# Reordering GpSimd's scatters and row normalisation, and VectorE's opening, in an attention and mixture-of-experts kernel

## The chip, the cores and the metric

The kernel runs on one core of a Trainium2 chip. The metric is the device time of one execution in microseconds (us); a lower time is better.

## What is computed

32 sequences of 112 tokens with 512 channels pass through one block: layer norm, causal cross attention with 16 heads against a latent context (its first 112 rows are all that the mask leaves), a residual; then layer norm again, a router that picks two of eight experts for each token, the experts' gated products, a shared gated product, and a second residual.

```python
x = x + xattn(layernorm(x), ctx_512, Wq, Wkv_expand, Wout)
n = layernorm(x)
router = n @ gate_w.T;  probs = softmax(router);  top_p, top_i = top_k(probs, 2)
y = sum over the two chosen e of top_p * ((silu(n @ fc1[e].T) * (n @ fc2[e].T)) @ proj[e].T)
y = y + sigmoid(n @ shared_gate.T) * ((silu(n @ s1.T) * (n @ s2.T)) @ shared_proj.T)
x = x + y
```

## The kernel before

**Number format.** Each large product is made of three passes: every operand is split into a high part (fp32r, made on ScalarE, or on GpSimd for some) and the rest (made on VectorE), and TensorE (PE) adds high*high, high*low and low*high (`product`, L818 to L825).

**Three stages.** Stage A (to about 430 us) is attention, router and the lists of tokens of each expert. Stage C (to about 1050 us) runs the experts over 63 tiles of 128 gathered rows. Stage B runs the shared product for the rest of the tokens and adds the routed rows. The last part of stage A already carries the first block of the shared product ("chunks", groups 8 and 9), so that TensorE has work while routing ends.

**Stage A** is a software pipeline over steps t = 4g + j, with g a group of four sequences and j the place in it. In step t TensorE does, in this order: the value product of sequence t, mask and scores of t (L933 to L943), the transposes of the probabilities of t-1 (L952), the transposes of the inverse softmax sums of t-1 (L960), the attention output of t-1 (L971), the transposes of the normalised rows of t-3 (L980, `normT`), the output projection of t-2, the router of t-3 (L1009), then queries of the next group and keys. In groups 8 and 9 the projection comes ahead of `normT`. ScalarE does the 16 exponentials of step t (L1247), with the copy of the transposed inverse sums in the middle of them (L1225), and the copies out of PSUM. VectorE does the reciprocal of the sums (`rinv`, L1672), the row maxima (L1679) and `minus_max` (L1681), the residual, the statistics of both layer norms, and the routing choices.

**Order of the work.** Each engine has its own program, written out by hand, and takes its instructions in that order; semaphores carry the dependences. The list of PSUM banks and turns is at L45 to L58.

**GpSimd (POOL) in stage A** (`body`, L1456 to L1491). In each step t it does, in this order:
- the *spread* of the inverse sums of t-1 (`rinv_wide`, L1464), for which TensorE waits ahead of L960;
- in steps j = 0 and j = 2 the split of half a group's context (L1426, L1428), which the keys wait for;
- `scaled_root(t + 1)` (L1415, L1417): the inverse root of the first layer norm, which `minus_max` of t+1 needs;
- from group 3 to group 8, *scatters*: indirect DMAs that write token numbers into the experts' lists (L1435), eight a group, three in j = 0, three in j = 1 and two in j = 2. In j = 0 `move_ids` (L1444) comes first;
- the *rows*: inverse root of the second layer norm of sequence t-2 (L1415, L1417) and its normalised rows (`xn`, L1486), which `normT` transposes on TensorE in step t+1 and SyncE (SP) stores.

**SyncE** issues the loads in program order (L571 to L584 at the beginning): the query weights (`WEIGHTS[1]`, 1 MB), context, `xT` of two sequences, the key and value weights (`WEIGHTS[0]`, 512 KB), `x` of sequence 0, and so on. From `xT` of sequence 4 on a load waits for a buffer's split. The store of rows in step t waits for `xn2_ready` (L626).

**The beginning.** The layer norm's mean is folded into the query weights: TensorE multiplies the raw query weights by a matrix of 1/512 (`weight_means`, L834 to L839), VectorE subtracts the result (`centre`, L1575 to L1579) from each half of the columns, ScalarE and VectorE split the halves. VectorE's order is `x_lo(0)`, `x_lo(1)`, `weights_lo(0)` (key and value weights), `centre(0)`, `centre(1)`, `weights_lo(1)`, `weights_lo(2)`, masks, `stats1(0)`, `x_lo(2)`, `x_lo(3)`, `weights_lo(3)`, `x_lo(4)` to `x_lo(7)`, and then the row maxima of step 0 (L1611 to L1624, L1679). ScalarE's order is at L1178 to L1193.

## Time and profile before

| what | value |
|---|---|
| median of 3 runs | 1514.06 us (1513.85 to 1518.33) |
| the profiled execution, its own time | 1515.46 us |
| its span in the trace | 1513.7 us |
| mean granted TensorE clock | 0.995 of full speed |
| busy: TensorE / VectorE / ScalarE / GpSimd | 98% / 57% / 43% / 39% |
| chain of waits that ended last | TensorE 70% of the span, all others 1% or less each |

A time in the rows counts from the first instruction. "A B ENGINE Lnnn OP out<-in xN [I <-X]" is a stretch of N like instructions of line nnn that begins at A, lasts B, and ahead of which the engine sat idle for I until X let it go. PEld is TensorE's weight load.

### The profile page before, as it was taken

Reading aid. Unit: us, or ns where it says so; the run is one execution under the profiler, and the core shown is the slowest. Engines: PE = TensorE matmul, PEld = TensorE weight load, DVE = VectorE, ACT = ScalarE, POOL = GpSimd, SP = SyncE. Lnnn points to the kernel's source line nnn. Section 1 sums busy time; section 2 is a strip of 40 time slices with the busy share of each in tenths; the row PEclk is TensorE's granted clock in tenths of the full one; section 3 lists DMA queues with packets and bytes.
Section 4 is the critical chain, followed back from the end, with each engine's and each line's share of the span. In section 5 each row is a group of like instructions: output and inputs, shape, how many; then the busy total and the mean of one; then the engine's idle time right before and its main releaser. Section 6 shows DMA issues by size and latency. Waiting matters only on the chain.

```text
span 1513.7 us, 28281 instructions
## 1 busy us (share of the span) xinstructions
PE 1480.5 (98%) x10026; PEld 1257.8 (83%) x10026; DVE 860.0 (57%) x1460; ACT 653.2 (43%) x1836; POOL 586.8 (39%) x503
## 2 busy tenths in 40 slices
PE   6999999999889999999999999999999999999999
PEld 5888888888678899999999999887888888888887
DVE  5566776777765587876877867455223332233322
ACT  5999998999854323323323323332112121111211
POOL 3333456555552387685865864102100001000010
PEclk9999999999999999999999999999999999999999
DMA  7244466555375589767877764553203022030210
GB/s 244 67 118 117 104 125 94 123 108 124 65 155 111 155 324 329 270 251 264 282 244 267 275 222 170 176 207 86 95 15 112 28 67 61 12 111 28 63 49 28
DMA packets 102905, 217.44 MB, mean 144 GB/s; under 512 B 43696, under 2 KB 48816, under 8 KB 98064
## 3 DMA queue, kind: packets, MB, share of 16 engines
q1 hardware_dynamic: 91184, 184.71, 40.0%
q0 software_dynamic: 11616, 31.35, 7.1%
q8 instruction: 63, 1.03, 0.3%
q14 instruction: 42, 0.34, 0.1%
HBM read 168.86 MB, written 47.17 MB: 143 GB/s over the span
## 4 chain that ended last, share of the span: by engine, by line
PE 70%; issue 1%; DVE 1%; DMA 0%; POOL 0%; ACT 0%; POOLq 0%; DVEq 0%; ACTq 0%
PE psum L823 53%; PE psum L1142 11%; PE psum L902 2%; PE psum L1044 2%; PE psum L1068 1%; DMA routed<-expert_out_dram,slot_b 0%; DVE base L2007 0%; DVE base L2046 0%; DVE nT_lo L1942 0%; PE psum L1009 0%; POOL routed L1552 0%; PE psum L980 0%; POOL rs L1417 0%; PE psum L971 0%; DVE h_s L2019 0%
## 5 line engine op out<-in xcount | busy, mean ns | idle before, releaser
L1552 POOL DMA_INDIRECT routed<-expert_out_dram,slot_b x56 | 56.3, 1006 | 480.3 <-DVE slot_b L2001 327.8
L1247 ACT ACTIVATE probs<-psum,minus_max,rs 112x112 f32<-112x112 f32 x512 | 222.2, 503 | 3.8 <-DVE minus_max L1681 3.7
L2019 DVE TENSOR_TENSOR h_s<-psum,silu_s 128x512 f32<-128x512 f32 x66 | 45.7, 692 | 303.0 <-PE psum L823 303.0
L823 PE MATMUL psum<-nT_hi,ws_hi 128*128 128x512 f32 x528 | 209.6, 397 | 3.3 <-DVE nT_lo L1942 3.0
L823 PE MATMUL psum<-nT_lo,ws_hi 128*128 128x512 f32 x528 | 209.2, 396 | 0.0
L823 PE MATMUL psum<-nT_hi,ws_lo 128*128 128x512 f32 x528 | 209.1, 396 | 0.0
L1524 POOL DMA_INDIRECT xg<-normed_dram,tile_ids x63 | 150.0, 2381 | 35.6 <-DMA tile_ids<-lists_dram 13.3
L823 PE MATMUL psum<-wj_hi,gT_hi 128*128 128x352 f32 x504 | 162.8, 323 | 0.0
L823 PE MATMUL psum<-wj_hi,gT_lo 128*128 128x352 f32 x504 | 162.3, 322 | 0.0
L823 PE MATMUL psum<-wj_lo,gT_hi 128*128 128x352 f32 x504 | 161.8, 321 | 0.0
L1367 ACT ACTIVATE silu_s<-psum 128x512 f32<-128x512 f32 x66 | 39.4, 598 | 243.9 <-PE psum L823 243.9
L1247 ACT ACTIVATION_READ_ACCUMULATOR probs<-psum,minus_max,rs 112x1 f32 x512 | 135.5, 265 | 0.0
L1370 ACT ACTIVATE hs_hi<-h_s 128x512 fp32r<-128x512 f32 x66 | 41.7, 632 | 200.4 <-DVE h_s L2019 200.4
L1927 DVE TENSOR_TENSOR wj_lo<-wj_raw,wj_hi 128x2816 fp32r<-128x2816 f32 x35 | 121.6, 3474 | 9.6 <-POOL wj_hi L1507 7.2
L823 PEld LDWEIGHTS psum<-nT_hi,ws_hi 128*128 128x128 f32 x528 | 99.5, 189 | 27.6 <-DVE nT_lo L1942 3.4
L1507 POOL TENSOR_SCALAR wj_hi<-wj_raw 128x2816 fp32r<-128x2816 f32 x34 | 87.4, 2569 | 83.4 <-issue 76.1
L823 PEld LDWEIGHTS psum<-nT_hi,ws_lo 128*128 128x128 f32 x528 | 99.6, 189 | 24.0
L823 PEld LDWEIGHTS psum<-nT_lo,ws_hi 128*128 128x128 f32 x528 | 99.6, 189 | 23.5
L1142 PE MATMUL psum<-ws_lo,hs_hi 128*128 128x512 f32 x264 | 103.4, 392 | 0.0
L1142 PE MATMUL psum<-ws_hi,hs_hi 128*128 128x512 f32 x264 | 103.3, 391 | 0.0
L1142 PE MATMUL psum<-ws_hi,hs_lo 128*128 128x512 f32 x264 | 102.9, 390 | 0.0
L823 PEld LDWEIGHTS psum<-wj_lo,gT_hi 128*128 128x128 f32 x504 | 94.9, 188 | 2.6
(253 smaller groups left out, 3437.5 us busy)
## 6 DMA issues: line engine op xcount, KB each, us to landing
wj_raw<-in_w_experts SPq DMA_DIRECT2D x35, 1408.0 KB, 6.6
wj_raw<-in_w_experts SPq DMA_DIRECT2D x35, 768.0 KB, 5.7
wj_raw<-in_w_shared SPq DMA_DIRECT2D x22, 768.0 KB, 5.7
expert_out_dram<-y_c SPq DMA_DIRECT2D x63, 256.0 KB, 3.3
base<-x_dram SPq DMA_DIRECT2D x8, 1024.0 KB, 5.7
xT_raw<-in_xT SPq DMA_DIRECT2D x32, 224.0 KB, 4.8
x_in<-in_x SPq DMA_DIRECT2D x32, 224.0 KB, 4.7
x_res<-in_x SPq DMA_DIRECT2D x32, 224.0 KB, 4.8
```

The costliest lines, as they stand in the source:

```text
L823: mm = pe.matmul(out_ap, u, v, start=(n == 0), stop=(n == last))
L902: mm = pe.matmul(bank(j), u, v, start=(c == 0 and q == 0), stop=(c == SC - 1 and q == 2))
L1044: mm = pe.transpose(psum[:, XT_BANK, c * P:(c + 1) * P], xg[b][:, c * P:(c + 1) * P], ident[:, :])
L1142: mm = pe.matmul(bank(j), u, v, start=(i == 0 and q == 0), stop=(i == SC - 1 and q == 2))
L1247: done = act.activation(probs[:, j % 2, 4 * r + m, :], psum[0:SEQ, r, m * SEQ:(m + 1) * SEQ], ACT.Exp, bias=minus_max[:, r, m:m + 1], scal ...
L1367: act.activation(silu_s[:, :], bank(b), ACT.Silu).then_inc(emptied_b[b], 1)
L1370: act.activation(hs_hi[:, i % 2, :], h_s[:, :], ACT.Copy).then_inc(S["hs_hi_made"], 1)
L1507: pool.tensor_scalar(wj_hi[b][:, FC_COLS], wj_raws[b][:, FC_COLS], 1.0, 0.0, ALU.mult, ALU.add).then_inc(S["wc_hi_made"], 1)
L1524: pool.indirect_dma_start(out=xg[b][:, :], out_offset=None, in_=normed_dram, in_offset=bass.IndirectOffsetOnAxis(ap=tile_ids[:, k % ROUND: ...
L1552: pool.indirect_dma_start(out=routed[:, b % 2, c, :], out_offset=None, in_=expert_out_dram, in_offset=bass.IndirectOffsetOnAxis(ap=slot_b[ ...
L1927: dve.tensor_tensor(wj_lo[b][:, FC_COLS], wj_raws[b][:, FC_COLS], wj_hi[b][:, FC_COLS].bitcast(F32), ALU.subtract).then_inc(S["wc_split"], 1)
L2019: dve.tensor_tensor(h_s[:, :], bank(b), silu_s[:, :], ALU.mult).then_inc(emptied_b[b], 1)
```

## The change

Three parts. At the beginning, the load of the key and value weights is issued second; the means come in two products of 256 columns each, in two PSUM banks and with a signal each; ScalarE splits the key and value weights ahead of the first two `xT`; and VectorE centres half 0 first, splits the key and value weights and `xT`, splits half 0, and only then centres and splits half 1. On GpSimd, two scatters are issued in each of the four steps, right behind the spread and ahead of the context split and `scaled_root`. And from sequence 25 on, the rows of t-3 are made in step t right behind the spread, where the rows of t-2 were made at the end of step t. So in steps 28 to 32 the spread comes ahead of the rows that it used to follow.

```diff
             sp.dma_start(WEIGHTS[1][1], WEIGHTS[1][0]).then_inc(w_loaded[1], 16)
+            sp.dma_start(WEIGHTS[0][1], WEIGHTS[0][0]).then_inc(w_loaded[0], 16)
             sp.dma_start(ctx_in[:, :], ctxT[0]).then_inc(S["ctx_loaded"], 16)
             load_xT(0)
             load_xT(1)
-            sp.dma_start(WEIGHTS[0][1], WEIGHTS[0][0]).then_inc(w_loaded[0], 16)
...
             def weight_means():
-                for k in range(KC):
-                    mm = pe.matmul(bank(0), mean_f[:, :], wq_raw[:, k, :], start=(k == 0), stop=(k == KC - 1))
-                mm.then_inc(S["mean_step"], 1)
+                for i in range(2):
+                    cols = slice(i * C // 2, (i + 1) * C // 2)
+                    for k in range(KC):
+                        mm = pe.matmul(bank(i, P, C // 2), mean_f[:, :], wq_raw[:, k, cols], start=(k == 0), stop=(k == KC - 1))
+                    mm.then_inc(S["mean_step"], 1)
...
             def first_front():
+                weights_hi(0)
                 for t in range(2):
                     x_hi(t)
-                weights_hi(0)
...
+            def rows(t):
+                n, b = t + 1, t % 2
+                inverse_root(mv2, rs2, b, "stats2", "rstd2_made", n)
+                if t >= 2:
+                    wait_filled(pool, (t + 1) // TB, (t + 1) % TB, "normT")
+                    pool.wait_ge(xn2_stored[b], 16 * (t // 2))
+                pool.wait_ge(S["rstd2_made"], 2 * n)
+                settled(pool)
+                pool.tensor_scalar(xn2[:, b, :], x1[:, b, :], mv2[:, b, 0:1], rs2[:, b, 1:2], ALU.subtract, ALU.mult).then_inc(S["xn2_ready"], 1)
+            FROM = (NG - 1) * TB - 3
...
                         pool.tensor_copy(rinv_wide[:, :, :], rinv[:, :].unsqueeze(2).to_broadcast([SEQ, HEADS, HD])).then_inc(S["rinv_spread"], 1)
+                    if there(g, j, 3) and t - 3 >= FROM:
+                        rows(t - 3)
+                    if 3 <= g < NG + 1:
+                        if j == 0:
+                            if g == 3:
+                                pool.wait_ge(S["lists_zeroed"], 16)
+                            else:
+                                move_ids(g - 3)
+                        scatter(g - 2, ITEMS[2 * j:2 * j + 2])
                     if j == 0 and before(g, NG):
                         split_context(2 * g + 2, g, 1)
                     if j == 2 and before(g, NG - 1):
                         split_context(2 * g + 3, g + 1, 0)
                     if there(g, j, -1):
                         scaled_root(t + 1)
-                    if routes(g - 1) and before(g, NG + 1):
...
-                        if j < 3:
-                            scatter(g - 2, ITEMS[3 * j:3 * j + 3])
-                    if there(g, j, 2):
...
+                    if there(g, j, 2) and t - 2 < FROM:
+                        rows(t - 2)
...
             def centre(half):
-                dve.wait_ge(S["mean_step"], 2)
+                dve.wait_ge(S["mean_step"], 2 + half)
...
+            centre(0)
+            weights_lo(0)
             x_lo(0)
             x_lo(1)
-            weights_lo(0)
-            centre(0)
+            weights_lo(1)
             centre(1)
-            weights_lo(1)
             weights_lo(2)
```

## Rows read from the trace of the kernel before

**Rows 1.** Page, part 1: busy time, share of the span, instructions
```profile
PE 1480.5 (98%) x10026; PEld 1257.8 (83%) x10026; DVE 860.0 (57%) x1460; ACT 653.2 (43%) x1836; POOL 586.8 (39%) x503
```
**Rows 2.** Waits of TensorE: whole span, then 130 to 388 us (total, times, longest)
```profile
PE psum L960 <- POOL rinv_wide L1464: 10.3, 11, 2.8
...
PE psum L960 <- POOL rinv_wide L1464: 2.5, 7, 0.5
```
**Rows 3.** Timeline of TensorE in group 7 and at its end
```profile
386.25 0.35 PE L823 MATMUL psum<-ctx_hi,wkv_hi 128*128 128x224 f32 x1
...
388.86 0.38 PE L933 MATMUL psum<-mask_r,ident_r 32*32 32x448 bf16 x8 [0.70 <-ACT probs L1247]
...
394.57 0.95 PE L960 MATMUL psum<-ident,rinv_wide 112*128 112x112 f32 x4 [2.68 <-POOL rinv_wide L1464]
...
403.33 1.05 PE L943 MATMUL psum<-kT,qT 32*112 32x112 f32 x32
...
429.77 0.41 PE L960 MATMUL psum<-ident,rinv_wide 112*128 112x112 f32 x2 [2.75 <-POOL rinv_wide L1464]
```
**Rows 4.** Timeline of GpSimd in group 7 and at its end
```profile
379.63 0.66 POOL L1428 TENSOR_TENSOR ctx_lo<-ctx_in,ctx_hi 128x224 fp32r<-128x224 f32 x1
...
386.92 1.07 POOL L1435 DMA_INDIRECT lists_dram<-token_id,slots_i  x1 [0.86 <-POOL token_id L1444]
...
390.72 0.19 POOL L1415 TENSOR_SCALAR rs<-mv 112x1 f32<-112x1 f32 x1
...
391.88 2.08 POOL L1486 TENSOR_SCALAR xn<-x,mv,rs 112x512 f32<-112x512 f32 x1 [0.31 <-POOL rs L1417]
393.92 0.60 POOL L1464 COPY rinv_wide<-rinv 112x512 f32<-112x512 f32 x1
...
427.07 2.09 POOL L1486 TENSOR_SCALAR xn<-x,mv,rs 112x512 f32<-112x512 f32 x1 [0.31 <-PE psum L952]
```
**Rows 5.** Timeline of VectorE: the reciprocals of steps 29 and 32
```profile
389.75 0.24 DVE L1672 RECIPROCAL rinv<-rsum 112x16 f32<-112x16 f32 x1
...
426.26 0.25 DVE L1672 RECIPROCAL rinv<-rsum 112x16 f32<-112x16 f32 x1
```
**Rows 6.** Timeline of ScalarE: the last of 16 exponentials of one step
```profile
399.56 0.32 ACT L1247 ACTIVATION_READ_ACCUMULATOR probs<-psum,minus_max,rs 112x1 f32 x1
```
**Rows 7.** Stretches: busy us (x) of PE, PEld, DVE, ACT, POOL; PEclk; DMA share; GB/s
```profile
37.00:39.00 2.00, 2.00 (x13) 2.00 (x12) 1.93 (x4) 1.38 (x4) 0.00 (x0) 0.50 0.76 204
395.00:398.00 3.00, 3.00 (x40) 2.39 (x39) 1.16 (x4) 3.00 (x16) 1.15 (x3) 0.50 0.03 5
```
**Rows 8.** Timeline of VectorE at the beginning
```profile
7.64 1.23 DVE L1589 TENSOR_TENSOR n_lo<-xT_raw,n_hi 128x448 fp32r<-128x448 f32 x2 [7.64 <-ACT n_hi L1170]
10.21 1.62 DVE L1584 TENSOR_TENSOR wkv_lo<-wkv_raw,wkv_hi 128x1024 fp32r<-128x1024 f32 x1 [1.34 <-ACT wkv_hi L1165]
11.75 2.34 DVE L1578 TENSOR_TENSOR wj_raw<-wj_raw,psum 128x1024 f32<-128x1024 f32 x2
...
23.75 2.91 DVE L1589 TENSOR_TENSOR xT_lo<-xT_raw,xT_hi 128x448 fp32r<-128x448 f32 x4 [1.98 <-ACT xT_hi L1170]
26.57 1.08 DVE L1679 TENSOR_REDUCE smax<-psum 112x8 f32<-112x896 f32 x1
```
**Rows 9.** Timeline of TensorE at the beginning: means, first queries, mask of step 1
```profile
5.97 5.16 PE L838 MATMUL psum<-wj_raw,mean_f 128*128 128x512 f32 x8 [5.97 <-DMA wj_raw<-in_wq]
...
15.45 0.34 PE L823 MATMUL psum<-n_hi,wq_hi 128*128 128x224 f32 x1 [1.98 <-DVE wq_lo L1584]
...
35.03 0.38 PE L933 MATMUL psum<-mask_r,ident_r 32*32 32x448 bf16 x8 [2.45 <-ACT probs L1247]
```
**Rows 10.** Timeline of ScalarE at the beginning: high parts of the centred halves
```profile
12.99 2.19 ACT L1165 ACTIVATE wq_hi<-wj_raw 128x1024 fp32r<-128x1024 f32 x2 [2.82 <-DVE wj_raw L1578]
```
**Rows 11.** Timelines of GpSimd and VectorE: a scatter beside a weight split
```profile
440.33 2.01 POOL L1435 DMA_INDIRECT lists_dram<-token_id,slots_i  x1 [0.18 <-issue]
...
440.20 1.22 DVE L1860 TENSOR_TENSOR fc_lo<-wj_raw,fc_hi 128x1024 fp32r<-128x1024 f32 x1
```

More of the change, by code:

```diff
@@ L1576, in centre @@
                 cols = slice(half * C // 2, (half + 1) * C // 2)
-                dve.wait_ge(S["mean_step"], 2)
-                dve.tensor_tensor(wq_raw[:, :, cols], wq_raw[:, :, cols], bank(0)[:, cols].unsqueeze(1).to_broadcast([P, KC, C // 2]),
+                dve.wait_ge(S["mean_step"], 2 + half)
+                dve.tensor_tensor(wq_raw[:, :, cols], wq_raw[:, :, cols], bank(half, P, C // 2).unsqueeze(1).to_broadcast([P, KC, C // 2]),
                                   ALU.subtract).then_inc(S["wq_centred"], 1)
```

13 lines of the change are left out of this document (removed).

## The prediction

> **What bounds the kernel now.** I read the busy shares first, then TensorE's waits, then the timelines around the longest of them. TensorE is busy for 1480.5 us [rows 1], so at most some 33 us of idle time (1513.7 of span less 1480.5) can be won at all, and a change that adds no work to TensorE and takes none away is worth what it does to those gaps. The largest entry among them is the one this change touches: TensorE waits ahead of L960 for the spread of the inverse sums, 11 times for 10.3 us, of which 2.5 us in seven waits lie in 130 to 388 us [rows 2]. The other 7.8 us are four waits in group 7 and at its end, 2.68 and 2.75 us the longest [rows 3].
>
> **Group 7, where the gain should be.** Of step 29 the reader should see three times. The reciprocal is ready at 389.99 [rows 5]. GpSimd is then in a run of three scatters from 386.92 on, root and rows follow in 390.72 to 393.96, 3.24 us, and only then comes the spread, 0.60 us [rows 4]. TensorE has waited 2.68 when it starts at 394.57 [rows 3]. With the change the spread meets a free engine. In step 28 GpSimd has done its spread at about 378.7 (the context split behind it ends at 380.29 and takes some 1.2), then come the rows of 25, 3.3 us to 382.0, `move_ids` 0.20 + 0.86 = 1.1, two scatters 2.5 (three and their gaps took 390.72 - 386.92 = 3.8), context split 1.2 to 386.8, root about 0.9 to 387.7 [rows 4]. It is idle when the reciprocal lands; the spread ends at about 390.75, ahead of 391.89 (394.57 less 2.68) [rows 3]: the wait is gone.
>
> What is late next is the exponentials. Mask of step 29 starts at 388.86, released by the exponentials of step 28; those of step 29 end at 399.56 + 0.32 = 399.88 [rows 3, 6]. From release to the next end that is 11.0 us, 11.17 with the hand-over, and no step with scores can be shorter: exponentials, mask, scores, maxima, exponentials is a closed loop. The next scores came at 403.33, where this loop would have had them at 389.16 + 11.17 = 400.3 [rows 3]. So step 29 lost 3.0 us against the loop, made of the wait of 2.68 and of TensorE at half clock in 395 to 398 behind it (granted 0.50, its 1.2 GHz) [rows 7]. New: the sums start at 391.95. From sums to scores it took 403.33 - 394.57 = 8.76, of which the half clock cost 1.5 (half of 3.0) [rows 3, 7], so 7.26 at full clock. Between them `normT` waits for the rows of 26, which now come behind the spread: 390.75 + 3.3 = 394.05, where outputs are done at some 393.4: a new wait of 0.7. Scores could start at 391.95 + 7.26 + 0.7 = 399.9, just ahead of the loop's 400.3. **Gain 3.0 us**; bounds 1.3 (the loop is missed by a later `normT`, or the half clock comes back at another place) and 3.2. The waits of the other two steps, 7.8 - 2.68 - 2.75 = 2.4 together, I count at nothing: I take them to lie in the loop's slack, behind which TensorE waits for exponentials anyway, as the 0.70 at 388.86 shows [rows 3].
>
> At the end of the group no exponentials follow and TensorE is the bound again. The reciprocal is done at 426.51 [rows 5], rows of 29 run 427.07 to 429.16 [rows 4], sums start at 429.77 [rows 3]. New, the spread starts some 0.15 behind the reciprocal, ends at 427.3, and the transposes of the probabilities end at 427.02: sums at 427.35. **Gain 2.4 us**; bounds 2.0 and 2.75. The rows of 29 then take 427.3 to 430.6, and `normT` stands behind outputs and projection there, so it is covered. From here on TensorE is the bound, and what it needs hangs on its own earlier work, so all moves along.
>
> **Groups 3 to 6.** Eight scatters stay eight; only their places change. The 2.5 us of waits there come in seven pieces of up to 0.5 [rows 2], most of them on steps in which VectorE's reciprocal itself is late, which no order on GpSimd mends. I take **0.3 us**, bounds 0 and 1.0. What is moved behind the scatters: `scaled_root` by at most 3.6 us, of which the need comes a whole step later; and the context split in j = 0, by 1.1 + 2.5 = 3.6 us. In group 7 it ended at 380.29 and the keys began at 386.25 [rows 3, 4]; new it ends at 386.8 with the rows of 25 ahead of it too, so the keys wait 0.6. The slack behind the keys is the 0.70 for which TensorE sat idle at 388.86 [rows 3], so it costs nothing, and 0.1 to 0.4 if the scatters are slower. In groups 3 to 6 there are no rows ahead of it, 3.3 us more slack. Two scatters in j = 3 are new, on an engine 39% busy [rows 1]. The next group's `move_ids` waits for them a step later, and the slots of the next choice only at the end of that step.
>
> A scatter of 2.01 us, where the one at 386.92 took 1.07 [rows 4], ran beside VectorE's split of a weight chunk [rows 11]. Behind the spread stand maxima out of PSUM and only short splits, so I add nothing; if each pair took 1 us more, groups 3 to 6 would still fit and the keys of group 7 would lose about as much. The Trainium skill (SBUF — State Buffer, "SBUF: two separate sides") says that a VectorE operation with two SBUF inputs holds a port pair that GpSimd also needs, for the whole instruction. By that rule, which rows 11 fit, the maxima cost a scatter nothing and the sum stays.
>
> **The beginning.** VectorE works through a fixed list up to the first maxima at 26.57: from 7.64 that is 18.93, less idle 1.34 and 1.98 [rows 8] = 15.6 us of work, and the change leaves that sum alone. Its start moves. Centring needs half 0 of the means: 5.97 plus something between 2.6 (half of 5.16 [rows 9]) and 3.4 if the first matmuls are the slow ones; I take 3.2, 9.2. Against that the two idle pieces go (1.34, because the key weights are in ScalarE's hands before; 1.98, because the queries are done before VectorE needs `xT` of 4). One is added: `centre(1)` is now directly ahead of `weights_lo(2)`, between them lies ScalarE's high part, 2.19 / 2 = 1.1 [rows 10], 1.2 with the hand-over. 9.2 + 15.6 + 1.2 = 26.0 against 26.57: **gain 0.6 us**, bounds -0.9 (centring slower beside GpSimd's mask work, a later `xT` load, which waits for `x_lo(2)`) and 1.8 (no bubble). TensorE's first queries come at about 9.2 + 1.2 + 1.5 + 1.2 + 1.2 = 14.3 instead of 15.45 [rows 8, 9], but step 1's mask at 35.03 waits for exponentials [rows 9], so only VectorE's 0.6 counts. The 512 KB moved ahead of context and `xT` delay those by at most 3 us, since 1 MB has landed 5.97 after the start [rows 9]; `xT` landed by 7 before and VectorE now wants it at 12.0, so that is hidden. The half load of the means costs the same columns.
>
> The granted clock is 0.50 in 37 to 39 [rows 7], behind the idle 2.45 at 35.03 [rows 9]; if TensorE finishes its queries up to 1.5 us earlier, that idle grows, and the half clock stays; taken as it was. The Trainium skill (TensorE: Matmul & The Clock Gate, "The HAM clock gate") says that idleness brings the clock down to 1.2 GHz; here it would make the longer idle at 35 worse and the removed one at 394 better, which the rows above already hold.
>
> **The sum** against the profiled execution: 3.0 + 2.4 + 0.3 + 0.6 = 6.3 us, 1515.46 - 6.3 = 1509.2. That execution lies 1.4 above the median of 1514.06; against the median the forecast is **1507.8 us**.
>
> **Rivals.**
> - *The loop swallows group 7.* `normT` now waits for rows that follow the spread, in each of steps 28 to 31. If TensorE reaches the mask later than the exponentials end, part of the 3.0 is given back: with 1.3 in place of 3.0, nothing in groups 3 to 6 and nothing at the beginning, the gain is 3.7, 1510.4. For: the slack I found in step 29 is 0.4. Against: steps 30 and 31 have more. This lies within 0.3%.
> - *The beginning and the middle gain more.* The start is worth 1.8 and the middle 1.0: 8.2 us, 1505.9. For: two idle pieces go on VectorE. Against: the bubble.
> - *Slower: the context split is late.* In j = 0 it stands behind `move_ids` and two scatters; if these take 2.0 us each as in [rows 11], or wait for slots that VectorE has not yet made, the keys of groups 3 to 7 come late and each late microsecond lengthens a step, since TensorE is full there. It decides once the pair and `move_ids` exceed about 7 us. At 2.5 us for each of 5 groups it costs 12.5 less the 6.3: 6.2 slower, 1520.3. Against: only scatters beside a weight split were long.
> - *The change does not do what it says*: the spread's wait is then due to VectorE, not to GpSimd. Then 1514. Against: the reciprocal is 4 us ahead of the spread in step 29 [rows 4, 5].
>
> **How the numbers follow.** The forecast 0.60, the loop 0.18, the larger gain 0.12, the late split 0.04, no effect 0.06. A difference of 0.3%, 4.5 us, is about what a measurement of this kernel can tell from no change: faster means below 1509.5. The forecast's own range is 1506 to 1510, a small part of it above 1509.5. Faster 0.68, within 0.27, slower 0.05. The range, 1504.2 to 1512.8 (the ends of the two, widened by what the bounds leave), takes in the first two rivals and leaves out the last two.
>
> **What would show it.** Right: no wait ahead of L960 over 0.5 us in group 7; exponentials of steps 28 to 31 ending 11.2 us apart; short waits (under 1 us) of `normT` for `xn` in their place; first maxima at 26.0, with VectorE idle for 1.2 ahead of the second half of `wq_lo`. Wrong: a step of 12 us or more in group 7, the mask there released by TensorE's own work; keys waiting for `ctx_lo`; a new gap in the chunks behind 430 us.

## The result, and the profile after

| what | before | after |
|---|---|---|
| median, one comparison on one chip (9 runs each) | 1515.52 us (1513.51 to 1518.33) | 1511.96 us (1509.58 to 1513.91) |
| ratio | 1 | 0.9977, 95% interval 0.9966 to 0.9987 |
| profiled execution: its time, span, mean granted clock | 1515.46, 1513.7 us, 0.995 | 1511.73, 1510.0 us, 0.997 |

The change takes 0.23% off, 3.5 us, where 6.3 was forecast: inside the range, but within 0.3% of no change. The spans differ by 3.7 us, and they can be divided at the ends of the exponentials (last `ACTIVATION_READ_ACCUMULATOR` of a step, start plus duration):

| stretch | before | after | gain | forecast |
|---|---|---|---|---|
| to the end of step 0's exponentials | 34.89 | 34.14 | 0.75 | 0.6 |
| from there to the end of step 28's | 353.82 | 353.88 | -0.06 | 0.3 |
| steps 29 to 31 | 36.51 | 35.25 | 1.26 | 3.0 |
| from there to the end of the span | 1088.47 | 1086.69 | 1.78 | 2.4 |

The second row holds more than groups 3 to 6. Those are steps 12 to 27, which took 204.19 us before and 203.92 after: a gain of 0.27, beside the 0.3 of the forecast. The rest of the row is step 1, 0.30 shorter, and steps 2 to 11, 0.61 longer, nearly all of it in step 6 (12.97 us instead of 12.40), ahead of any scatter. The changed kernel profiled again (e14) has that too (12.93); e1, e4 and e6, with the same opening, do not (12.40). Its cause is open.

**Group 7.** Page of after, part 1:

```profile
PE 1479.8 (98%) x10034; PEld 1257.8 (83%) x10034; DVE 857.0 (57%) x1460; ACT 653.8 (43%) x1836; POOL 588.6 (39%) x503
```

The shares of [rows 1] stand, and the work is all but the same (TensorE has eight matmuls more). Waits of TensorE after, in 380 to 455 us and, the last line, in 130 to 388 (total, times, longest):

```profile
PE psum L982 <- POOL xn L1467: 1.8, 2, 1.1
PE psum L954 <- ACT probs L1249: 1.3, 1, 1.3
PE psum L823 <- POOL ctx_lo L1430: 1.0, 1, 1.0
PE psum L935 <- ACT probs L1249: 1.0, 2, 0.5
PE psum L982 <- DVE logits L1653: 0.6, 1, 0.6
PE psum L962 <- POOL rinv_wide L1479: 0.3, 1, 0.3
...
PE psum L962 <- POOL rinv_wide L1479: 3.5, 8, 0.5
```

The four waits for the spread, 7.8 us in [rows 2, 3], have shrunk to 0.3 (L962 is the old L960). In their place stand the rows (`xn`, 1.8), the split context (`ctx_lo`, 1.0) and the logits (0.6). In 130 to 388 us the waits for the spread rose from 2.5 [rows 2] to 3.5. The timeline of TensorE shows where the new waits lie:

```profile
386.70 0.37 PE L823 MATMUL psum<-ctx_hi,wkv_hi 128*128 128x224 f32 x1 [1.01 <-POOL ctx_lo L1430]
...
388.84 0.59 PE L935 MATMUL psum<-mask_r,ident_r 32*32 32x448 bf16 x16
...
392.82 0.57 PE L962 MATMUL psum<-ident,rinv_wide 112*128 112x112 f32 x4
...
406.21 0.60 PE L982 MATMUL psum<-ident,xn 112*128 112x112 f32 x4 [0.63 <-POOL xn L1467]
...
417.90 0.60 PE L982 MATMUL psum<-ident,xn 112*128 112x112 f32 x4 [1.14 <-POOL xn L1467]
...
425.38 0.60 PE L962 MATMUL psum<-ident,rinv_wide 112*128 112x112 f32 x4 [0.31 <-POOL rinv_wide L1479]
...
449.45 0.57 PE L982 MATMUL psum<-ident,xn 112*128 112x112 f32 x4 [0.60 <-DVE logits L1653]
```

In step 29 (first three lines) the sums start without a wait, as forecast. But the mask there starts at 388.84 with no release by ScalarE behind it: the exponentials of step 28 were done 0.82 earlier, as ScalarE's timeline shows for the last one of steps 28 and 29:

```profile
387.70 0.32 ACT L1249 ACTIVATION_READ_ACCUMULATOR probs<-psum,minus_max,rs 112x1 f32 x1
...
400.50 0.31 ACT L1249 ACTIVATION_READ_ACCUMULATOR probs<-psum,minus_max,rs 112x1 f32 x1
```

From 388.02 to 400.81 are 12.79 us where the closed loop wants 11.2. GpSimd's timeline tells why the keys waited:

```profile
378.75 2.08 POOL L1467 TENSOR_SCALAR xn<-x,mv,rs 112x512 f32<-112x512 f32 x1 [0.31 <-POOL rs L1419]
380.91 0.24 POOL L1446 TENSOR_SCALAR token_id<-token_id 112x4 int32<-112x4 int32 x1
383.14 1.08 POOL L1437 DMA_INDIRECT lists_dram<-token_id,slots_i  x1 [2.00 <-DVEq L1813]
384.52 0.94 POOL L1437 DMA_INDIRECT lists_dram<-token_id,slots_i  x1 [0.31 <-issue]
385.53 0.38 POOL L1428 TENSOR_SCALAR ctx_hi<-ctx_in 128x224 fp32r<-128x224 f32 x1
385.99 0.66 POOL L1430 TENSOR_TENSOR ctx_lo<-ctx_in,ctx_hi 128x224 fp32r<-128x224 f32 x1
```

The first scatter stands still for 2.00 us, for slots that VectorE has only then made, and the split stands behind it. It ends at 386.65. Behind the idle TensorE the clock fell. After, stretches (busy us (x) of PE, PEld, DVE, ACT, POOL; PEclk; DMA share; GB/s):

```profile
16.00:19.00 3.00, 2.52 (x23) 2.33 (x22) 1.87 (x4) 2.96 (x6) 0.00 (x0) 1.00 0.09 30
387.60:390.60 3.00, 3.00 (x44) 1.82 (x46) 0.79 (x2) 1.92 (x5) 0.97 (x3) 0.50 0.86 129
```

So the half clock of [rows 7] did not go with the wait of 2.68; it stands 7 us earlier, behind a new one. The first line is for the beginning, next.

**The beginning.** Timeline of VectorE after, centring, both halves of `wq_lo`, first maxima; then TensorE, first queries and mask of step 1:

```profile
9.18 1.22 DVE L1587 TENSOR_TENSOR wj_raw<-wj_raw,psum 128x1024 f32<-128x1024 f32 x1 [9.18 <-PE psum L840]
...
13.67 1.21 DVE L1593 TENSOR_TENSOR wq_lo<-wj_raw,wq_hi 128x1024 fp32r<-128x1024 f32 x1
...
17.13 1.23 DVE L1593 TENSOR_TENSOR wq_lo<-wj_raw,wq_hi 128x1024 fp32r<-128x1024 f32 x1 [1.13 <-ACT wq_hi L1167]
...
25.82 1.08 DVE L1688 TENSOR_REDUCE smax<-psum 112x8 f32<-112x896 f32 x1
```

```profile
15.03 0.34 PE L823 MATMUL psum<-n_hi,wq_hi 128*128 128x224 f32 x1 [1.47 <-DVE wq_lo L1593]
...
34.28 0.38 PE L935 MATMUL psum<-mask_r,ident_r 32*32 32x448 bf16 x8 [3.02 <-ACT probs L1249]
```

Centring starts at 9.18 (forecast 9.2), the bubble is 1.13 (1.2), the first maxima stand at 25.82 (26.0), 0.75 ahead of [rows 8]. One thing differs that the forecast did not ask about: the first queries run at full clock (16 to 19 us, 1.00).

### The profile page after: what moved, and what is told of

It is laid out like the page before. It is cut to its first block, busy times and chain, and to the rows that moved or that the text cites. A ratio compares the mean times of both kernels' runs of the same rounds, so it can differ in the third digit from the quotient of the medians.

```text
span 1510.0 us, 28303 instructions
## 1 busy us (share of the span) xinstructions
PE 1479.8 (98%) x10034; PEld 1257.8 (83%) x10034; DVE 857.0 (57%) x1460; ACT 653.8 (43%) x1836; POOL 588.6 (39%) x503
## 3 DMA queue, kind: packets, MB, share of 16 engines
q8 instruction: 63, 1.03, 0.3%
## 4 chain that ended last, share of the span: by engine, by line
PE 83%; ACT 9%; DVE 4%; issue 2%; DMA 1%; POOL 1%; DVEq 0%; POOLq 0%; ACTq 0%; SPq 0%
PE psum L823 60%; PE psum L1144 11%; ACT probs L1249 6%; PE psum L904 2%; PE psum L1046 2%; PE psum L954 2%; PE psum L945 1%; PE psum L1070 1%; PE psum L973 1%; ACT probsT L1238 1%; PE psum L1011 1%; DMA wj_raw<-in_w_shared 1%; PE psum L962 1%; PE psum L982 1%; DVE smax L1688 0%
## 5 line engine op out<-in xcount | busy, mean ns | idle before, releaser
L1249 ACT ACTIVATION_READ_ACCUMULATOR probs<-psum,minus_max,rs 112x1 f32 x512 | 132.0, 258 | 0.0
```

The source lines that it names most:

```text
L1249: done = act.activation(probs[:, j % 2, 4 * r + m, :], psum[0:SEQ, r, m * SEQ:(m + 1) * SEQ], ACT.Exp, bias=minus_max[:, r, m:m + 1], scal ...
```

## The experiments

Each was timed in 5 to 12 executions, beside the kernel before on the same chip: e1 to e4 on one occasion, then e5 to e8, e9 to e11, e12 to e15, and e16 with e17. Across occasions only the ratios can be compared. "28 to 31" is the time from the end of step 28's exponentials to that of step 31's, "rest" what follows, both in the profiled execution; "clock" is the mean granted clock of all timed executions (0.994 for those of before in every comparison, 0.996 for the changed kernel's in the first section).

| kernel | ratio to before, 95% | median us | clock | 28 to 31 | rest |
|---|---|---|---|---|---|
| e1 opening alone | 1.0016 (1.0007 to 1.0025) | 1517.61 | 0.994 | 37.84 | 1089.9 |
| e2 scatters alone | 0.9977 (0.9969 to 0.9986) | 1510.68 | 0.995 | 33.80 | 1089.0 |
| e3 rows alone | 0.9959 (0.9946 to 0.9971) | 1509.25 | 0.997 | 35.52 | 1088.5 |
| e4 changed, split first | 0.9968 (0.9955 to 0.9980) | 1509.59 | 0.997 | 33.62 | 1087.6 |
| e5 changed, old opening | 0.9967 (0.9953 to 0.9981) | 1508.73 | 0.997 | 33.78 | 1085.2 |
| e6 changed, gap filled | 0.9977 (0.9968 to 0.9986) | 1510.52 | 0.997 | 33.77 | 1086.5 |
| e7 opening, gap filled | 1.0028 (1.0019 to 1.0037) | 1519.32 | 0.994 | 38.02 | 1089.9 |
| e8 split first, old opening | 0.9958 (0.9946 to 0.9971) | 1509.12 | 0.997 | 33.65 | 1087.8 |
| e9 pairs in group 7 only | 0.9963 (0.9948 to 0.9978) | 1509.69 | 0.998 | 33.61 | 1085.5 |
| e10 changed, no bubble | 0.9968 (0.9956 to 0.9980) | 1511.84 | 0.996 | 35.23 | 1086.8 |
| e11 e9 with e10's opening | 0.9975 (0.9959 to 0.9990) | 1512.14 | 0.997 | 33.62 | 1086.6 |
| e12 key weights first | 0.9963 (0.9951 to 0.9976) | 1509.82 | 0.998 | 33.77 | 1087.2 |
| e13 halved centring | 0.9956 (0.9943 to 0.9968) | 1509.25 | 0.997 | 33.79 | 1088.8 |
| e14 changed again | 0.9970 (0.9958 to 0.9981) | 1511.13 | 0.996 | 33.78 | 1088.8 |
| e15 old opening again | 0.9967 (0.9953 to 0.9980) | 1510.09 | 0.997 | 33.76 | 1086.7 |
| **e16 e13, split first** | **0.9934 (0.9919 to 0.9948)** | **1505.33** | 0.999 | 33.61 | 1086.3 |
| e17 halved centring alone | 0.9994 (0.9985 to 1.0003) | 1513.80 | 0.995 | 36.55 | 1091.4 |

**One part each (e1 to e3), on the kernel before.** The edits are the parts of the change, each alone. e1 has all that it does to loads, means, ScalarE's order and VectorE's list:

```diff
+            centre(0)
+            weights_lo(0)
             x_lo(0)
             x_lo(1)
-            weights_lo(0)
-            centre(0)
+            weights_lo(1)
             centre(1)
-            weights_lo(1)
```

e2 has the pairs of scatters and nothing else:

```diff
+                    if 3 <= g < NG + 1:
...
+                        scatter(g - 2, ITEMS[2 * j:2 * j + 2])
```

e3 has the rows behind the spread from sequence 25 on:

```diff
+                    if there(g, j, 3) and t - 3 >= FROM:
+                        rows(t - 3)
```

> The kernel before with the opening alone. Theory A (the opening is worth what VectorE's list gives, and the rest of the program only moves along): first maxima at 25.8 us in place of 26.57, first sixteen exponentials done at 34.1 in place of 34.89, and the whole run faster by 0.75 us, 0.05%; a half-clock stretch more or less moves one run by up to 1.7. Theory B (the opening is worth nothing by itself, because TensorE idles longer ahead of step 1 and comes back at half clock): under 0.3 us, with PEclk 0.5 in more of 34 to 42 us than before.

> The kernel before with two scatters a step behind the spread alone; rows stay at the end of the step. Theory A (the order of scatters is worth a few tenths in groups 3 to 6 and the wait for the sums in step 29 falls from 2.68 to under 1, since only the rows of 27 stand ahead of the spread, not three scatters): 1 to 2.5 us faster, exponentials of step 29 to 30 under 13 us apart. Theory B (scatters cost what they take wherever they stand, and the context split behind them makes keys late): 0 to 1 us, with keys waiting for ctx_lo in group 7.

> The kernel before with the rows of t-3 behind the spread from sequence 25 on, scatters in their old place (three, three, two, behind scaled_root). Theory A (the end of stage A is worth 2.4 and is due to the rows alone; in group 7 both parts are needed): sums of the last step start 2.4 to 2.8 us behind the exponentials' end in place of 4.5; the keys of step 28 do not wait, since the context split stands ahead of the scatters; 3 to 5 us faster in all, 0.2 to 0.33%. Theory B (each part is worth its share and this one is the small one): under 2 us.

Either edit on GpSimd makes the kernel faster alone (0.9977 and 0.9959); together, e5, they give 0.9967, which is not told apart from either. That they do not add up fits what the profiles show: both work on the same wait, the 2.68 ahead of the sums in step 29: the step from 29 to 30, 14.17 us before, takes 11.29 in e2 and 13.16 in e3 (there a wait of 1.61 for the rows, and half clock behind it). With the pairs of e2 the step from 28 to 29 pays 0.13, because its keys also wait 1.02 for `ctx_lo`; in e3 the split is where it was and they do not. At the end of stage A, e2 still waits 1.00 for the spread where before waited 2.75. The execution of e3 that was profiled is the slowest of its six (1514.45 us, median 1509.25), so that its profile does not show where most of its gain lies. The opening alone is slower by 2.4 us, though its exponentials of step 0 end 0.55 earlier than those of before.

**What the late keys cost (e4, e5, e8).** e4 is the changed kernel with the context split ahead of the pair:

```diff
+                    if j == 0 and before(g, NG):
+                        split_context(2 * g + 2, g, 1)
...
                     if 3 <= g < NG + 1:
...
                         scatter(g - 2, ITEMS[2 * j:2 * j + 2])
-                    if j == 0 and before(g, NG):
-                        split_context(2 * g + 2, g, 1)
```

> The changed kernel with one thing undone: the context split stands ahead of the scatters again. Theory A (the wait of 1.0 us of the keys for ctx_lo in step 28, and what follows it, eats a part of the 3.0 forecast for group 7): the keys do not wait, exponentials of step 28 to 29 end 11.2 to 11.5 us apart in place of 12.8, and the kernel is 1.0 to 1.6 us faster than the changed one. Theory B (the 12.8 us are due to the half clock in 387.5 to 390.9 alone, which comes whatever the keys do): 0.3 us or less, and that interval stays over 12 us.

> The changed kernel with the old opening: scatters and rows as changed, beginning as before. Theory A (the opening costs: alone it made the kernel 0.16% slower though its first exponentials end 0.5 to 0.75 us earlier): faster than the changed kernel by 1 to 2.5 us, so 0.30 to 0.40% faster than the one before. Theory B (the slower result of the opening alone is a chance of which stretches fell to half clock): slower than the changed kernel by 0.5 to 0.8 us, 0.18 to 0.2% faster than before.

> Scatters and rows as changed, context split ahead of the scatters, opening as before: the version that the first four runs point to. Theory A (opening costs 1 to 2.5, late keys cost 1.2 to 1.6): 5 to 7 us faster than the kernel before, 0.33 to 0.46%. Theory B (rows alone at 0.41% were the whole gain and moving the scatters adds nothing): 0.35 to 0.45% as well, but then within 0.05% of the rows alone, with group 7's exponentials 11.2, 11.2, 11.3 us apart and the time unchanged.

In e4 the keys start at 386.92 with no wait, and the mask is again released by the exponentials, so the loop is closed; step 29 takes 11.17 us instead of 12.79. Timeline of TensorE, e4:

```profile
386.92 0.35 PE L823 MATMUL psum<-ctx_hi,wkv_hi 128*128 128x224 f32 x1
...
389.04 0.38 PE L935 MATMUL psum<-mask_r,ident_r 32*32 32x448 bf16 x8 [0.21 <-ACT probs L1249]
```

e5 has the late keys without the half clock. TensorE's timeline, then a stretch of e5:

```profile
384.79 0.37 PE L823 MATMUL psum<-ctx_hi,wkv_hi 128*128 128x224 f32 x1 [1.01 <-POOL ctx_lo L1428]
```

```profile
387.00:391.00 4.00, 3.90 (x84) 3.22 (x76) 3.38 (x9) 3.19 (x11) 2.97 (x4) 1.00 0.58 167
```

Its step 29 takes 11.31. So the wait of 1.01 by itself costs 0.14 us (11.31 less 11.17; the slack covers the rest, as forecast), and the half clock that may follow it another 1.48. Of the eight other profiles with this wait (e2, e5, e6, e10, e12 to e15), seven kept the full clock in that step; e10 fell like the changed kernel (12.76). Whether the 1.5 us are paid thus changes from one execution to the next. Timed, e4 is not told apart from the changed kernel (0.9968 and 0.9977), nor e8 from e5 (0.9958 and 0.9967), as the intervals overlap: what the late keys cost is shown in the profiles, not in the medians. Nor does an execution that keeps the clock here always end earlier. In e14, the changed kernel profiled again, steps 29 to 31 took 33.78 us instead of 35.25, but the rest took 1088.8 instead of 1086.7, with 6.8 us of half clock from 423.8 on.

**The half clock at 35 us (e6, e7).** Seven more passes of the mask products shorten TensorE's gap ahead of step 1, from 3.02 to 1.68 us; the sums stay what they are, since each pass begins anew (`start=True`):

```diff
-                        for b in range(4):
+                        again = 7 if is_first(g) and j == 1 and i == 0 else 0
+                        for n, b in [(n, b) for n in range(1 + again) for b in range(4)]:
```

> The changed kernel with the mask products of step 1's first half issued seven times more than needed (each overwrites the one before, the result is the same), so that TensorE works in the 3.0 us in which it waited for the exponentials of step 0. Theory A (the opening's cost is the half clock that follows this idle time, which it made longer): no stretch at 0.50 in 34 to 42 us, steps 1 and 2 end 1 to 2 us earlier, 1 to 2 us faster than the changed kernel in the median. Theory B (that stretch is in ScalarE's shadow or comes at another place): within 0.5 us of the changed kernel.

> The kernel before with the opening and the same seven extra passes of the mask in step 1. Theory A (the opening alone loses to the half clock behind a longer idle): the 0.16% are gone and it is 0.05 to 0.2% faster than the kernel before. Theory B (the loss comes later, in group 7 and behind 427 us, where idle stretches meet another phase of the clock's control): it stays 0.1% slower than before or more.

In e6 the stretch of 34 to 38 us runs at 1.00, and step 1 takes 11.25 us instead of 12.21: the half clock behind the gap at 34 costs 1.0. But timed, e6 is where the changed kernel is, so theory A's gain of 1 to 2 us is not there. e7, the same on e1, is slower still. In its trace TensorE stands still twice in front of attention outputs, 1.41 and 1.65 us, put down to "issue", with operands that had long been made; and step 30 takes 15.52. Why it does so was not found out.

**Groups 3 to 6 (e9).** Pairs in group 7 alone:

```diff
+                    if g == NG - 1:
+                        if j == 0:
+                            move_ids(g - 3)
+                        scatter(g - 2, ITEMS[2 * j:2 * j + 2])
...
-                    if routes(g - 1) and before(g, NG + 1):
+                    if routes(g - 1) and before(g, NG + 1) and g != NG - 1:
```

> Opening of before, rows behind the spread from sequence 25 on, and two scatters a step in group 7 only (behind the context split); groups 3 to 6 and group 8 keep three, three and two in their old place. Theory A: two scatters a step in groups 3 to 6 lengthen each step j = 1 by some 0.3 us, 0.8 us over steps 11 to 26, and only group 7 has use for them. Then steps 11 to 26 take 190.1 us instead of 190.9, steps 29, 30 and 31 of group 7 take 11.2 to 11.3 us each, and the ratio is about 0.9955. Theory B: the order in groups 3 to 6 is indifferent, and what the rows showed there were chance stalls; then they take 190.9 again and the ratio stays at that of the kernel with two scatters everywhere (0.9958 in its own comparison).

Steps 12 to 26 take 190.75 us here; theory A (190.1) missed, though its mechanism is there. With pairs they take 190.72 to 190.92 in all twelve profiles, 12.71 where 12.39 was usual in the steps j = 1 of groups 3 to 5. With three, three and two they take 190.06 in e3, but 190.49 to 191.02 in before, e1, e9, e11 and e17, because one or two steps (17, 19 or 23) are 0.2 to 0.7 longer, each time at other places (and 194.78 in e7). Step 27, the last of group 6, is 0.1 to 0.2 shorter with pairs (13.02 to 13.08, where before, e1, e3, e9, e11 and e17 have 13.22 to 13.27). Over the whole of steps 12 to 27 pairs take 203.76 to 204.00, three, three and two take 203.33 in e3 and 203.74 to 204.29 in the other five. So the new order costs some 0.5 against a calm execution and nothing that shows against the usual one.

Where the 0.3 of a step comes from, the timelines of VectorE and GpSimd at the start of step 13 tell. After, then e9:

```profile
184.26 2.09 POOL L1467 TENSOR_SCALAR xn<-x,mv,rs 112x512 f32<-112x512 f32 x1 [0.31 <-PE psum L823]
184.47 1.04 DVE L1732 TENSOR_TENSOR aT_lo<-attnT,aT_hi 128x448 fp32r<-128x448 f32 x1 [1.53 <-ACT aT_hi L1260]
...
187.75 0.25 DVE L1681 RECIPROCAL rinv<-rsum 112x16 f32<-112x16 f32 x1
```

```profile
182.80 0.63 DVE L1735 TENSOR_TENSOR aT_lo<-attnT,aT_hi 128x448 fp32r<-128x448 f32 x1 [1.53 <-ACT aT_hi L1258]
183.09 2.29 POOL L1465 TENSOR_SCALAR xn<-x,mv,rs 112x512 f32<-112x512 f32 x1 [0.31 <-POOL rs L1417]
```

With no third scatter ahead of them, the rows of step j = 0 start 0.5 earlier in the step, and are running when VectorE comes to `aT_lo`, an operation with two operands in SBUF. It takes 1.04 us instead of 0.63; the reciprocal behind it, and the sums, are that much later. In e9 VectorE comes first, and GpSimd's rows are the ones that stretch, 2.29 instead of 2.08. It is the same at steps 17 and 21 of the changed kernel (1.03 and 1.04; 0.63 and 0.62 in e9).

**The opening (e10 to e15).** e10 exchanges two entries of VectorE's list, e11 has that opening on e9; e12 and e13 each have one half of the opening on e5. e10 and e11:

```diff
+            centre(1)
             weights_lo(1)
-            centre(1)
```

e12 (loads and ScalarE's order as in the change, means in one product):

```diff
+            weights_lo(0)
             x_lo(0)
             x_lo(1)
-            weights_lo(0)
             centre(0)
             centre(1)
```

e13 (loads and ScalarE's order as before, means in two products):

```diff
             x_lo(0)
             x_lo(1)
-            weights_lo(0)
             centre(0)
+            weights_lo(0)
             centre(1)
```

> The changed kernel with one exchange in VectorE's opening list: centre(1) ahead of weights_lo(1), so that ScalarE's high part of the second half is made while VectorE splits the first. Theory A: the opening is bound by VectorE's list, in which the 1.12 us of idle time ahead of the second wq_lo stands. Then the first maxima come at about 24.8 in place of 25.82, the first 16 exponentials end at about 33.1 in place of 34.14, and the kernel is about 1 us faster than the changed one (ratio about 0.997 against 0.9977), less what the first queries lose to the later first half. Theory B: the opening costs by what TensorE does (longer idle ahead of the mask of step 1 and half clock behind it); then the earlier exponentials shorten that idle too and the gain is larger, 2 us or more, ratio 0.9965. Theory C: what the opening costs has nothing to do with the bubble, and the ratio stays at 0.9977.

> The opening without the bubble on top of rows behind the spread and two scatters in group 7 only. Theory A (VectorE's list bounds the opening, the new scatter order costs in groups 3 to 6): first 16 exponentials end at 33.1, as in the old opening where its first queries ran at full clock (33.0), so it equals the one with the old opening within 0.5 us and is more even from run to run; ratio 0.995 to 0.9955. Theory C (the new opening costs by itself, bubble or not): 1.5 us slower than the kernel with the old opening in this call, as the changed kernel was against the one with its opening undone.

> Rows behind the spread and two scatters a step, and of the opening only one part: the load of the key and value weights second, and their high and low part first on ScalarE and VectorE; the means in one product and both halves centred together, as before. Theory A (the opening costs by the 1.1 us bubble ahead of the second wq_lo and nothing else): this part costs nothing, VectorE's idle 1.4 ahead of wkv_lo goes, first queries start at 15.5 to 15.8 as with the old opening, and the time is that of the old opening within 0.5 us. Theory B (the moved 512 KB delay xT or context, or ScalarE's order does): first maxima later than with the old opening by 0.5 us or more, and half or all of the opening's cost is here.

> Rows behind the spread and two scatters a step, and of the opening only the other part: the means in two products of 256 columns and centre(0) ahead of weights_lo(0), loads and ScalarE's order as before. Theory A (the cost is ScalarE's high part of the second half, which VectorE waits for where its split stands directly behind its centring): here weights_lo(0) lies between the two centrings and both halves are split one behind the other, so centring starts at 9.3, there is no bubble of 1.1, the first queries start ahead of 15.5, the first maxima stand at 24.6 or before, and the time is 0 to 0.8 us below the old opening's. Theory B (halving the means makes the beginning dearer or brings the half clock): slower than the old opening by 0.5 us or more.

> The changed kernel, beside the next one on the same chip, to price the opening in one comparison. Theory A (the opening is a net loss): 1.0 to 1.5 us slower than the kernel with its opening undone, part of it a larger number of executions with a mean granted clock of 0.997 and below. Theory B (the difference of 0.10% between them came from two comparisons on different occasions): equal within 0.5 us.

> The changed kernel with its opening undone, beside the last one on the same chip. Theory A: 1.0 to 1.5 us faster than the changed kernel; in its profile the first 16 exponentials end at 33.0 where the first queries run at full clock and at 34.8 where they run at half. Theory B: equal within 0.5 us.

The ratio of e10 (0.9968) is that of theory A, but not by its way: without the bubble the first maxima came later, at 27.46, not at 24.8. Timelines of TensorE and VectorE and a stretch, e10:

```profile
16.37 0.34 PE L823 MATMUL psum<-n_hi,wq_hi 128*128 128x224 f32 x1 [2.60 <-DVE wq_lo L1593]
```

```profile
24.67 2.87 DVE L1598 TENSOR_TENSOR xT_lo<-xT_raw,xT_hi 128x448 fp32r<-128x448 f32 x4 [1.91 <-ACT xT_hi L1172]
27.46 1.08 DVE L1688 TENSOR_REDUCE smax<-psum 112x8 f32<-112x896 f32 x1
```

```profile
17.00:20.00 3.00, 3.00 (x17) 3.00 (x16) 2.85 (x7) 2.78 (x4) 0.29 (x1) 0.51 0.00 0
```

The same two lines of VectorE, and the stretch of the first queries, in e5, which has the opening of before:

```profile
22.52 2.23 DVE L1596 TENSOR_TENSOR xT_lo<-xT_raw,xT_hi 128x448 fp32r<-128x448 f32 x4 [0.37 <-ACT xT_hi L1170]
24.67 1.08 DVE L1686 TENSOR_REDUCE smax<-psum 112x8 f32<-112x896 f32 x1
```

```profile
16.00:19.00 3.00, 3.00 (x28) 3.00 (x29) 2.85 (x6) 3.00 (x5) 0.00 (x0) 1.00 0.12 41
```

VectorE's idle time of 1.98 ahead of the four `xT_lo` [rows 8] is not a property of its list. ScalarE, which it waits for there, copies out the queries first. ScalarE's timeline, before:

```profile
22.71 0.54 ACT L1175 ACTIVATE qT<-psum 128x448 f32<-128x448 f32 x1 [2.07 <-PE psum L823]
23.15 1.04 ACT L1170 ACTIVATE xT_hi<-xT_raw 128x448 fp32r<-128x448 f32 x2
```

It waits 2.07 for TensorE there, whose queries ran at half clock, as the stretch of before shows:

```profile
16.00:19.00 3.00, 3.00 (x16) 3.00 (x16) 2.85 (x7) 2.78 (x4) 0.29 (x1) 0.50 0.20 72
```
The 19 profiles, by the gap ahead of the first queries:

| gap ahead of the queries, us | profiles | clock of the queries | first maxima at |
|---|---|---|---|
| 0.76 to 1.21 (e13, e16, e17) | 3 | full in all | 23.15 to 23.90 |
| 1.41 to 1.47 (changed, e1, e4, e6, e7, e14) | 6 | full in all | 25.82 to 26.13 |
| 2.42 (e2, e5, e9) | 3 | full | 24.57 to 24.72 |
| 1.97 to 2.60 (before, e3, e8, e10, e11, e12, e15) | 7 | about half | 26.37 to 27.46 |

The opening of before gives 24.6 or 26.5 to 27.1 as the clock falls; that of the change gives 26.0 always, because it shortens the gap but adds the bubble. Against the profile I had, that is a gain of 0.75; against an undisturbed execution a loss of 1.3; over the seven profiles that have the opening of before (25.8 on the mean, against 26.0) about nothing. e14 and e15, timed side by side, are 1511.13 and 1510.09 us with intervals that overlap, so a loss of 1.0 by the opening is not shown. e11 missed its theory A (exponentials of step 0 end at 35.74, not 33.1; ratio 0.9975, not told apart from e9), its queries too being at half clock. e12's part of the opening costs nothing that can be told (0.9963, beside 0.9967 for e15). e13 halves the means and keeps `weights_lo(0)` between the two centrings, so that ScalarE has time: no bubble (VectorE waits 0.89 and 0.47 for the means instead), a gap of 1.21, maxima at 23.90. Its ratio (0.9956) is not told apart from e15's either.

**The version that the parts point to (e16), and its opening alone (e17).** e16 is e13 with the context split ahead of the pair as in e4; e17 is before with e13's opening.

> The version that the runs so far point to: rows behind the spread, two scatters a step, the context split ahead of them, and of the opening only the halved means and centrings with both splits behind them. Theory: its parts add up. Keys of step 28 do not wait (1.0 us and the chance of a half clock behind it gone), steps 29 to 31 take 11.2, 11.3 and 11.2 us, first maxima at 24 to 24.5. Ratio 0.9945 to 0.9955, 2 to 3 us faster than the changed kernel. If the ratio is 0.9965 or more, what the parts showed one by one was within their intervals and does not add up.

> The kernel before with the halved means and centrings alone (no bubble), where the opening alone, with the bubble, was 0.16% slower than before. Theory A (the bubble and the later first maxima made that loss): 1 to 2 us faster than before, ratio 0.9985 to 0.9995. Theory B (with three scatters and rows ahead of the spread any earlier beginning is lost again in the waits of group 7 and in the half clock behind them): ratio 1.000 to 1.002, step 29 or 30 of group 7 at 13 us or more.

e16 takes 0.66% off before, and its interval (0.9919 to 0.9948) lies wholly below that of the changed kernel (0.9966 to 0.9987). It is the lowest ratio of all, but from five executions on one occasion, and its upper end meets the intervals of e3, e8, e9 and e13 (from 0.9943 to 0.9948 on), so that it is not shown to be faster than these. Timelines of TensorE and VectorE, and a stretch, e16:

```profile
14.85 0.34 PE L823 MATMUL psum<-n_hi,wq_hi 128*128 128x224 f32 x1 [0.76 <-DVE wq_lo L1593]
```

```profile
21.52 2.23 DVE L1598 TENSOR_TENSOR xT_lo<-xT_raw,xT_hi 128x448 fp32r<-128x448 f32 x4 [0.28 <-ACT xT_hi L1172]
23.66 1.08 DVE L1688 TENSOR_REDUCE smax<-psum 112x8 f32<-112x896 f32 x1
```

```profile
380.00:432.00 52.00, 46.67 (x515) 36.79 (x514) 37.87 (x101) 42.82 (x153) 30.61 (x37) 1.00 0.43 92
```

No gap ahead of the queries over 0.8, no wait for `ctx_lo`, the full clock through group 7. Its five timed executions had mean clocks of 0.998 to 1.000, those of before 0.992 to 0.997. Its ratio is below the 0.9945 to 0.9955 of the expectation (9.4 us gained, where that range is 6.8 to 8.3). By the estimate below, some 4.5 us of it go with the higher clock.

e17 is the reverse. Its exponentials of step 0 end at 31.46, 3.4 us ahead of before, and it comes out 1.0 us faster, not told apart from no change. Steps 29 to 31 still take 36.55. At the end of the group its clock is low for 10 us; it fell at 422.2, ahead of the wait of 2.09 for the spread and just behind an idle time of 1.14 that ended at 421.31. Timeline and stretch, e17:

```profile
425.81 1.01 PE L962 MATMUL psum<-ident,rinv_wide 112*128 112x112 f32 x4 [2.09 <-POOL rinv_wide L1466]
```

```profile
422.00:432.00 10.00, 7.91 (x57) 5.96 (x55) 2.36 (x9) 5.17 (x10) 6.60 (x7) 0.51 0.26 72
```

Its rest is 1091.4, 2.9 longer than before's. Step 30 with its 14.21 us is as theory B has it, the ratio of 0.9994 lies in the range of theory A. So while the long waits of group 7 are there, what is won earlier can be lost later in one execution; that it is so in the median is not shown. It does not explain in full why the opening alone, e1, is slower by 2.4 us. Its profile shows half clock twice as long as before's in step 30 (6.8 us; 15.50 in place of 14.17) and 1.4 us more in the rest, but also at equal mean clock its executions are about 2 us above before's. That stays open.

## Why the prediction was right or wrong

- **What bounds the kernel: right.** Sums late by GpSimd's order; taking any part of it away (e2, e3) made the kernel faster.
- **Group 7, 3.0 us: the step that failed.** "So the keys wait 0.6 ... inside the slack, it costs nothing" took two things for granted. The scatters were to start as soon as GpSimd was free; the first waited 2.00 for VectorE's slots, so the keys waited 1.01, not 0.6 (e4 shows it: with the split ahead the wait is gone). And I priced the wait as a delay only. As a delay it costs 0.14 (e5); with the half clock that followed in the profiled execution it cost 1.6, and the term measured 1.26. Three of the signs that were to show the forecast wrong are there: a step of 12.79 us whose mask TensorE's own work releases, keys that wait for `ctx_lo`, and the gap at 449.45. In the profiles where the clock held (e5, e6, e12 to e15) the same steps take 33.8 us, 2.7 less than before: there the term of 3.0 was nearly right. The rest of the step held: sums without a wait, steps 30 and 31 of 11.29 and 11.17, and `normT` waiting 0.63 and 1.14 (under 1 was said) inside the loop's slack. How much of the miss in the median this step explains is not shown: timed again (e14), the changed kernel gained 0.30% (0.19 to 0.42), some 4.5 us, and in its profile this stretch was nearly as forecast.
- **The end of stage A, 2.4: right, and partly given back.** The sums stand 2.11 behind the last exponentials instead of 4.55, 2.44 gained. Of this 0.60 goes in a gap at 449.45, which the prediction only named as a sign ("a new gap in the chunks behind 430 us"), and held to be impossible: "all moves along". VectorE copies the logits there behind a weight chunk's split, which hangs on a load, not on TensorE.
- **Groups 3 to 6, 0.3: right in size, by luck.** Steps 12 to 27 are 0.27 shorter, but 0.7 of what before took there is one long step (19, 13.58 us, where 12.86 is usual), which e1, e3, e11 and e17, with its order of scatters, do not have (e9 has it, 13.45). "Only their places change" was wrong: the waits for the spread rose from 2.5 to 3.5 us, because moving a scatter ahead of the rows moved the rows too, into VectorE's `aT_lo`. I weighed what VectorE does to a scatter, and not what GpSimd's rows, put elsewhere, do to VectorE.
- **The beginning, 0.6: right against the profile, wrong as a gain.** VectorE's start, bubble and end held. Its 15.6 us of work were 15.5 because two misses cancel: the two `x_lo` took 1.91 us, beside GpSimd's mask work, instead of 1.23, and the four `xT_lo` 2.30 instead of 2.91. So the first queries came at 15.03, not at 14.3. The base was a half clock execution: I read the idle 1.98 as a fixed part of the list, and counted that it "goes because the queries are done before". It is there or not by the clock of the queries (seven profiles with the opening of before, four at half clock).
- **Scatters beside VectorE.** In group 7 they took 0.94 to 1.08 us, as assumed. At 435.95 one took 2.00, beside the splits of a weight chunk of 1.22 and 0.69 us at 435.82 and 436.95. The `aT_lo` of 1.04 beside `xn` is the other side of the same contention. The Trainium skill (SBUF — State Buffer, "SBUF: two separate sides"), which the prediction cited for scatters alone, says that whichever of the two starts first has the port pair for the whole instruction, and the other is blocked. The traces agree that the later one is lengthened. They do not agree on how long: `aT_lo`, begun 0.21 behind `xn`, ended at 185.51, 0.84 ahead of the end of `xn` at 186.35. It took some 0.4 us more than its 0.63, where a block to the end of `xn` would have been some 1.9.

Of the rivals none came to pass as worked out. The nearest in time is the loop that swallows group 7 (1510.4), but `normT` did not break the loop. The slower rival named the mechanism, a late split behind scatters that wait for slots, and got the price of it wrong: in groups 3 to 6 it never reached the keys, and in group 7 it cost 1.6, not 2.5, and only where the clock fell.

## What to carry to other kernels

Before a wait is priced, ask what the clock was doing in the one execution profiled: an idle stretch that hangs on TensorE at half clock is no slack to be won by reordering another engine. A second profile of the same kernel can show it: e5 and e15 are one kernel, and VectorE's idle time ahead of the four `xT_lo` is 0.37 us in the one and 1.99 in the other. When work is moved ahead of something that TensorE needs, count what the moved work itself waits for, not only its duration. Parts that take away the same wait don't add up, and parts that each leave a gap short enough to keep the clock may be worth more together (e16, 9.4 us) than the whole change as made (3.5, and 4.5 when timed again).

## What the runs showed of the hardware

- **The times follow the clock.** The executions of one kernel differ by 5 us or more, and the time follows the mean granted clock: of 15 executions of before in the last comparison, the two at 0.997 took 1512.7 and 1513.4 us, the two at 0.992 took 1517.7 and 1517.9. Within one kernel, 0.001 of the mean clock goes with about 1.0 us (an estimate: lines through the executions of each kernel, 0.6 to 1.9). Whether the clock is all of the cause is not shown, as stalls and low clock can come together.
- **Gaps and the clock.** A gap of 0.76 to 1.47 us ahead of the first queries was never followed by 1.2 GHz in 9 profiles, one of 1.97 to 2.60 in 7 of 10, and of these ten the three that kept the clock (2.42 each) are longer than four that lost it (1.97 to 2.05). A gap of 1.0 ahead of the keys was followed by it in 2 of 9. So a length does not decide by itself. The Trainium skill (TensorE: Matmul & The Clock Gate, "The HAM clock gate") has idleness bring the clock down to 1.2 GHz; these rows agree in direction.
- **Long stalls of no visible cause**, 1.41 and 1.65 us (ending at 268.02 and 345.28), put down to "issue", in e7 alone. In the 3 us ahead of each the DMA engines were busy, a share of 0.87 and more, but so they were in 262 to 264 of the same trace (0.94), where TensorE never stood still, so the cause is open.
